# A 256-wide hybrid layer on 8 cores: block 0 of the first feed-forward computed in parts, the recurrence's state row on TensorE in four column groups, weights prepared earlier, and one load for the vectors and the convolution's weights

**Profile.** How to read it: one execution, slowest core, us unless ns; L and a number is a source line. 1 busy time by engine, 2 the same in 40 slices (tenths; PEclk the granted TensorE clock), 3 DMA queues, 4 the chain that set the end, 5 groups by cost and what they waited for, 6 DMA issues and landing times.

```text
span 108.6 us, 1983 instructions; the slowest of 8 cores (108.1 to 108.6 us)
## 1 busy us (share of the span) xinstructions
PE 100.0 (92%) x634; PEld 86.5 (80%) x634; DVE 79.1 (73%) x279; ACT 66.6 (61%) x175; POOL 44.7 (41%) x113
## 2 busy tenths in 40 slices
PE   6979769999999999999999999997988999999890
PEld 6979658888786688888798898865757999999790
DVE  0098933988897699769688995897867779777351
ACT  4002030979971666988898787457478788787700
POOL 6504267878887534040341432243270440342200
PEclk9999999999999999999999999999999999999999
DMA  2789999999600000000000000000000000000112
GB/s 91 126 333 315 303 252 330 310 325 358 223 2 0 0 0 3 6 0 3 0 0 0 6 0 0 0 0 0 0 0 6 0 0 0 0 3 6 48 48 97
DMA packets 3998, 8.68 MB, mean 80 GB/s; under 512 B 586, under 2 KB 1108, under 8 KB 3732
## 3 DMA queue, kind: packets, MB, share of 16 engines
q1 hardware_dynamic: 3988, 8.56, 25.1%
HBM read 8.03 MB, written 0.52 MB: 79 GB/s over the span
## 4 chain that ended last, share of the span: by engine, by line
PE 65%; DVE 13%; ACT 9%; POOL 5%; DMA 4%; issue 2%; POOLq 0%; SPq 0%; DVEq 0%
PE XA L614 7%; PE T L543 6%; PE BB L568 5%; PE A L347 5%; PE A L359 4%; PE BB L572 4%; DMA vec<-vectors 4%; PE T L347 3%; POOL rstd L911 3%; ACT NRM L721 3%; DVE X L1274 3%; PE A L463 2%; PE XA L359 2%; PE XB L359 2%; DVE NRM L1048 2%; ACT SQ L791 2%
## 5 line engine op out<-in xcount | busy, mean ns | idle before, releaser
L917 POOL TENSOR_TENSOR rstd<-ss,mhalf 128x1 f32<-128x1 f32 x24 | 14.9, 634 | 30.5 <-ACT SQ L791 30.5
L911 POOL TENSOR_TENSOR rstd<-ve,mhalf 128x1 f32<-128x1 f32 x16 | 9.3, 587 | 18.2 <-ACT NRM L721 12.9
L814 ACT ACTIVATE G<-T,vec,gam 128x256 f32<-128x256 f32 x24 | 12.2, 561 | 4.2 <-PE T L543 4.2
L543 PE MATMUL T<-ident,NRM 128*128 128x128 f32 x48 | 9.4, 294 | 1.0 <-ACT NRM L799 0.7
L721 ACT ACTIVATE NRM<-X,sbias 128x256 f32<-128x256 f32 x12 | 6.1, 506 | 6.8 <-DVE sbias L1030 6.5
L1017 DVE CAST GH<-G 128x256 fp32r<-128x256 f32 x20 | 5.9, 294 | 5.1 <-ACT G L814 4.8
L543 PEld LDWEIGHTS T<-ident,NRM 128*128 128x128 f32 x48 | 5.0, 140 | 4.4 <-ACT NRM L799 3.8
L568 PE MATMUL BB<-GH,W 128*128 128x256 f32 x48 | 7.7, 283 | 0.0
L1020 DVE TENSOR_TENSOR GL<-G,GH 128x256 fp32r<-128x256 f32 x20 | 7.5, 419 | 0.0
L614 PE MATMUL XA<-CT,BN 128*128 128x256 f32 x32 | 7.5, 382 | 0.0
L642 PE MATMUL T<-SQ 128*128 128x128 f32 x40 | 6.3, 332 | 1.0 <-DVE SQ L1318 1.0
(11 more groups left out here) (261 smaller groups left out, 288.7 us busy)
## 6 DMA issues: line engine op xcount, KB each, us to landing
QI<-q SPq DMA_DIRECT2D x6, 256.0 KB, 13.9
WF<-scales SPq DMA_DIRECT2D x6, 256.0 KB, 14.2
BN<-lru_b SPq DMA_DIRECT2D x1, 1024.0 KB, 10.8
CT<-lru_c SPq DMA_DIRECT2D x1, 1024.0 KB, 13.1
X<-x SPq DMA_DIRECT2D x2, 256.0 KB, 4.7
WFOLD<-w_fold SPq DMA_DIRECT2D x1, 512.0 KB, 6.2
WGATE<-w_gates SPq DMA_DIRECT2D x1, 512.0 KB, 7.2
WP<-w_p SPq DMA_DIRECT2D x2, 256.0 KB, 7.8
```

Of the source, the lines that this page charges most:

```text
L543: ins = pe.transpose(T[:, c, (t % TPP) * P:(t % TPP + 1) * P], NRM[:, t, c * P:(c + 1) * P], ident[:])
L814: act.activation(G[j][:, c], T[:, c, 0:PT], ACT.Gelu, scale=gam[:, b, c:c + 1], bias=col(V_BET + b, c)).then_inc(g_done, 1)
L911: pool.tensor_tensor(rstd[:, t:t + 1], ve[:, t:t + 1], mhalf[:], ALU.pow).then_inc(ln_rstd, 1)
L917: pool.tensor_tensor(rstd[:, t:t + 1], ss[:, t:t + 1], mhalf[:], ALU.pow).then_inc(ff_rstd, 1)
```

**Old kernel.**

- time, median of 2 runs: 111.28 us (111.06 to 111.5)
- the profiled execution's own time: 110.6 us
- its span in the trace: 108.6 us (cores 108.1 to 108.6)
- PE busy in the span: 100.0 us (92%)
- DVE, ACT, POOL busy: 79.1, 66.6, 44.7 us
- chain that ended last: PE 65%, DVE 13%, ACT 9%, POOL 5%, DMA 4%, issue 2%

**Computes.**

```python
x = x + attn_a(layernorm(x), ...)       # LN1: gelu(x Wp1 + bp1) * RGLRU(relu(conv(x Wp2 + bp2))), then Wp3
x = x + ffn(layernorm(x), ...)          # LN2: three blocks of two quantised 256x256 linears
x = x + attn_b(layernorm(x), ...)       # LN3: one step of a linear recurrence
x = x + ffn(layernorm(x), ...)          # LN4: the same six linears again

# ffn, weights dequantised: w = (q / 7.5 - 1) * scale + lora_b @ lora_a
for blk in range(3):
    y = gelu(layernorm(h @ w[2*blk].T + b[2*blk]))
    h = h + y @ w[2*blk+1].T + b[2*blk+1]

# attn_b, state x_re, x_im of 512 values, the same for every token
xn = lam * x_state + gammas * (u @ B.T)          # complex
y = 2 * Re(xn @ C.T) + u @ D.T
```

**Patch.**

- Block 0 of the first feed-forward is computed in parts like the other blocks (its plain fp32 matmuls are gone). The high and low parts of weights 0 and 1, made before in the stretch from LN3 to LN4, are now made ahead of that block, and weight 0 is centred as its parts are made. The other weights are scaled and made whole earlier.
- The state is written into every 32nd column of a zeroed tile, and TensorE multiplies it with CT in eight matmuls, four column groups of 32 wide, ahead of LN2's transposes. ScalarE copies the result, the row of ones adds up the columns, and the split of the row is finished before the first feed-forward's second pair. The eight steps on VectorE are gone.
- The vectors travel in the same load as the convolution's two weights. Their own load is gone, and what reads them now waits for that one. LN1 of the first pair is ahead of it on VectorE, and its transposes are ahead of the folding on PE; its copies are on ScalarE. The warm-up has 15 matmuls and not 20.
- The convolution's output is written ahead of the last steps of the exponential chains; the load of weight 1 is ahead of CT.
- Around LN3 the orders of sums, copies and transposes differ; the copy of the last tile is on VectorE.

```diff
@@ -79,9 +79,9 @@
 COPIED = (3, 2, 4, 5)
-CENTRED_LATE = (2, 4)
+CENTRED_LATE = (0, 2, 4)
 CHAIN = (5, 0, 6, 0, 0, 0)
-WARM_UP = 20
+WARM_UP = 15
 def build_program(nc):
@@ -89,9 +89,8 @@
     x_d = dram("x", [P, NT, D])
-    vec_d = dram("vectors", [P, VW])
     rows_d = dram("bias_rows", [NROW - 1, D])
-    wfold_d = dram("w_fold", [P, 2, KC, D])
+    fold_vec_d = dram("w_fold_vectors", [P, 2 * KC * D + VW])
     wp1_d = dram("w_p1", [P, KC, D])
...
@@ -131,7 +130,9 @@
         W = sb("W", [P, NW, 2, KC, D], F32R)
-        WFOLD = sb("WFOLD", [P, 2, KC, D])
+        FOLDVEC = sb("FOLDVEC", [P, 2 * KC * D + VW])
+        WFOLD = FOLDVEC[:, 0:2 * KC * D].rearrange("p (a k d) -> p a k d", a=2, k=KC)
+        vec = FOLDVEC[:, 2 * KC * D:]
         WP1 = sb("WP1", [P, KC, D])
...
@@ -179,7 +179,7 @@
         root_eps = sb("root_eps", [P, 1])
-        st = sb("st", [P, 2, SC])
+        st = sb("st", [P, 2 * SC, RANK])
         st_out = sb("st_out", [P, D])
...
@@ -291,11 +292,11 @@
         def parts_of_weight(i):
-            return (i - 2) % NLIN + 1
+            return i + 1
         def gn(use, b, j):
-            return NPAIR * (ffn(use, b) - 1) + j
+            return NPAIR * ffn(use, b) + j
         def nh(use, b, j):
...
@@ -309,8 +310,7 @@
             pair(0)
-            sy.dma_start(vec[:], vec_d).then_inc(ld["vec"], 16)
-            sy.dma_start(WFOLD[:], wfold_d).then_inc(ld["fold"], 16)
+            sy.dma_start(FOLDVEC[:], fold_vec_d).then_inc(ld["fold"], 16)
             pair(1)
...
@@ -324,11 +324,12 @@
             ff_weight(0)
+            ff_weight(1)
             sy.wait_ge(rows_zero, 1)
...
             sy.dma_start(CT[:], c_d).then_inc(ld["c"], 16)
-            for i in range(1, NLIN):
+            for i in range(2, NLIN):
                 ff_weight(i)
...
@@ -384,10 +385,8 @@
                     pe.wait_ge(ln_norm, NT * r + t + 1)
-                    if r == LN2 and t >= TPP:
-                        pe.wait_ge(n_hi, NT * LN2 + KC)
-                    elif r == LN4 and t >= TPP:
-                        pe.wait_ge(n_lo, KC)
+                    if into_h and t >= TPP:
+                        pe.wait_ge(n_lo, KC * (NPAIR * (r == LN4) + 1))
                     elif r == LN3 and t >= TPP:
...
@@ -469,7 +467,7 @@
                 elif (use, b, j) == (0, 0, 1):
-                    pe.wait_ge((lru_done, wf_done)[i], 1)
+                    pe.wait_ge((lru_done, lrow_ready)[i], 1)
                 elif b == 0:
...
@@ -481,23 +479,13 @@
                 ln = NT * (LN2, LN4)[use]
-                if (use, b, j) == (0, 0, 0):
-                    pe.wait_ge(wf_done, 1)
-                elif j == 0 and (use == 0 or b == 0):
+                if use == 0 and j == 0:
                     pe.wait_ge(wf_hi, parts_of_weight(2 * b))
...
                     ffa_row(use, b, j, i)
-                if (use, b) == (0, 0):
-                    for i in range(TPP):
-                        for k in range(KC):
-                            pe.wait_ge(n_hi, ln + KC * j + k + 1)
-                            ins = pe.matmul(out[i], H[j][:, k, i * P:(i + 1) * P], WF[0][:, k, :], start=False, stop=(k == KC - 1))
-                        ins.then_inc(a_mm, 1)
-                    return
-
                 def high_share(i, k):
...
@@ -547,17 +535,7 @@
             def ffb(use, b, j):
                 f = ffn(use, b)
-                if (use, b) == (0, 0):
-                    if j == 0:
-                        pe.wait_ge(wf_done, 2)
-                    for m in range(KC):
-                        for k in range(KC):
-                            pe.wait_ge(g_done, KC * (NPAIR * f + j) + k + 1)
-                            ins = pe.matmul(h_bank(j, m), WF[1][:, k, m * P:(m + 1) * P], G[j][:, k, :],
-                                            start=False, stop=(k == KC - 1), skip_group_check=True)
-                        ins.then_inc(b_mm, 1)
-                    return
-                if j == 0 and (use == 0 or b == 0):
+                if use == 0 and j == 0:
                     pe.wait_ge(wf_hi, parts_of_weight(2 * b + 1))
...
@@ -616,12 +594,21 @@
+            def state_columns():
+
+                pe.wait_ge(state_done, 1)
+                pe.wait_ge(wf_done, 1)
+                for n in range(2 * SC):
+                    g = n % (P // RANK)
+                    ins = pe.matmul(XB[g * RANK:(g + 1) * RANK, 0, :], st[:, n, :], CT[:, n // SC, n % SC, :],
+                                    start=(n < P // RANK), stop=(n >= P // RANK), skip_group_check=True)
+                ins.then_inc(state_mm, 1)
+
             def state_row():
-                pe.wait_ge(x_done, NT + TPP)
                 pe.wait_ge(state_sum, 1)
                 pe.wait_ge(id_zero, 3)
-                pe.matmul(B[1][0:2 * LOW_ROW, 0:D], ones[:], st_out[:], start=True, stop=True).then_inc(lrow_mm, 1)
+                pe.matmul(XB[0:2 * LOW_ROW, 1, :], ones[:], st_out[:], start=True, stop=True).then_inc(lrow_mm, 1)
             def lru(t):
...
@@ -630,20 +617,22 @@
                     pe.wait_ge(x_done, NT + t + 1)
-                pe.wait_ge(n_hi, NT * LN3 + t + 1)
+                if t < NT - 1:
+                    pe.wait_ge(n_hi, NT * LN3 + t + 1)
+                else:
+                    pe.wait_ge(n_hi_fourth, 1)
                 for k in range(KC):
                     pe.matmul(lru_bank(t), H[t // TPP][:, k, t % TPP * P:(t % TPP + 1) * P], WD[:, k, :], start=(k == 0), stop=False)
-                pe.wait_ge(lrow_ready, 1)
                 add_row(lru_bank(t), R_LRU, first=False, last=True).then_inc(l_mm, 1)
...
                 pe.matmul(T[:, 0, 0:P], SQ[:, 0, 0:P], SQ[:, 0, 0:P], start=True, stop=True)
+            pe.wait_ge(consts, 1)
+            turn_norm(LN1, 0)
             fold_conv(0)
             fold_conv(1)
-            pe.wait_ge(consts, 1)
-            turn_norm(LN1, 0)
             fold_conv_bias()
...
@@ -660,8 +649,10 @@
             project3(1)
+            state_columns()
             turn_norm(LN2, 0)
             fold_lru(1, 0)
+            state_row()
             def last_layer(use):
...
@@ -671,10 +662,7 @@
                     ffb_tokens_begin(use, 1, i)
-                ffb_tokens_end(use, 1, (0,))
-                if use == 0:
-                    turn_norm(LN3, 0, (0,))
-                ffb_tokens_end(use, 1, (1,))
+                ffb_tokens_end(use, 1, (0, 1))
             def feed_forward(use):
...
@@ -690,11 +678,10 @@
             feed_forward(0)
-            state_row()
-            turn_norm(LN3, 0, (1,))
+            turn_norm(LN3, 0)
             for t in tiles(0):
                 lru(t)
-            turn_norm(LN3, 1)
+                turn_norm(LN3, 1, (t,))
             for t in tiles(1):
...
@@ -726,12 +713,13 @@
                     act.wait_ge(ln_turn, NT * r + t + 1)
-                    act.activation(H[j][:, :, i * P:(i + 1) * P], norm_bank(r, t), ACT.Identity).then_inc(n_hi, 1)
+                    last_of_three = r == LN3 and t == NT - 2
+                    act.activation(H[j][:, :, i * P:(i + 1) * P], norm_bank(r, t), ACT.Identity).then_inc(n_hi, 1 + last_of_three)
             def h_start_high(r, j, c):
                 act.wait_ge(ln_turn, NT * r + TPP * (j + 1))
-                act.activation((H if r == LN2 else HH)[j][:, c], h_bank(j, c), ACT.Identity).then_inc(n_hi, 1)
+                act.activation(HH[j][:, c], h_bank(j, c), ACT.Identity).then_inc(n_hi, 1)
             def conv_out(j):
@@ -782,6 +770,11 @@
+            def lru_row_high():
+                act.wait_ge(lrow_mm, 1)
+                act.wait_ge(id_zero, 3)
+                act.activation(lrow[0:2 * LOW_ROW], XB[0:2 * LOW_ROW, 1, :], ACT.Identity).then_inc(lrow_high, 1)
+
             def ff_squares(use, b, j):
@@ -814,14 +807,15 @@
+            norm_copy(LN1, 0)
             act.wait_ge(fold_mm, KC)
             act.activation(WC[:], flat3(B[0]), ACT.Identity).then_inc(conv_copied, 1)
+            conv_out(0)
             norm_copy(LN1, 1)
-            conv_out(0)
+            gate_tanh_a(0)
             conv_out(1)
...
             act.activation(small[:, M_LMOD], logs[:, Z_NU], ACT.Exp, scale=-1.0).then_inc(lmod, 1)
-            gate_tanh_a(0)
             gate_tanh_x(0)
...
@@ -834,12 +828,18 @@
                 lora_copy(i)
+            weight_high(0)
             ln_squares(LN2, 0)
...
                 lora_copy(i)
+            weight_high(1)
+            act.wait_ge(state_mm, 1)
+            act.activation(st_out[:], XB[:, 0, :], ACT.Identity).then_inc(state_sum, 1)
             for c in range(KC):
                 h_start_high(LN2, 0, c)
+            lru_row_high()
             ln_squares(LN2, 1)
+            weight_high(2)
             act.wait_ge(bias_sum, 1)
             def ffn_layers(use):
@@ -847,13 +847,11 @@
                         if (use, b, j) == (0, 0, 0):
-                            ff_norms(use, b, j, (0,))
-                            weight_high(2)
```

(160 more changed lines are left out.)

**Predicted.** Bound by PE nearly throughout, by latency through the other engines at the start and between LN3 and LN4. Gains of 0.6 (left at block 0), 0.6 (block 0) and 1.1 (LN3 to LN4) sum to 2.3: 109.0 us, range 107.3 to 111.0.

**After the run.** The edit cost 1.6% of the run time.

The change made the kernel slower: 112.5 us (median of 11 runs, 111.79 to 114.14) against 110.63 us for the kernel before beside it (10 runs). The ratio is 1.0164, 95% interval 1.0128 to 1.0199, or 1.8 us. The slowest core's span in the trace went from 108.6 to 110.0 us, by 1.4 us; the traced execution of the kernel after is its fastest one (111.79 us).

A forecast was written before the change was run, and what follows sets the result against it.

The forecast's parts named there:

- The start: Up to the gates: LN1 first and output ahead of the exponential chain start the gates near 13 us, winning about 2.2.
- Ahead of block 0: Before feed-forward block 0: 0.6 us left of 2.2; GpSimd and VectorE cap it, state matmuls and ones cost PE 1.3.
- GpSimd's chain for the state: Ahead of LN2's roots in GpSimd's queue: ends only 0.5 to 1 us earlier than 35.66 us, capping the gain.
- Block 0 in parts: First feed-forward's block 0: four linears in parts save 1.2 us, waits for new splits give back half, leaving 0.6.
- LN3 to LN4: Between LN3 and LN4: no low part of weight 1, no state row split and new orders win 1.1 us.
- The rival that I had named: State matmuls: column groups don't overlap, 3.4 us not 0.9; VectorE's splits delay block 0; 112.3 us; over 2% slower: 0.06.
- The falling clock: At the start, within the rival: the shorter warm-up may lower the clock, slower than 112.3 us; over 2% slower: 0.06.

The follow-up runs named there:

- the three edits together: The kernel after with weight 5 whole a half-step earlier, the state row back on VectorE and the first pair's sums ahead of weight 0: ratio 1.0095.

**Why the prediction was wrong.**

The prediction was 109.0 us, 2.3 us faster; by the ratio the kernel became 1.8 us slower, 112.5 against 110.63 us. Of these 4.1 us between forecast and result, the traces put 1.5 in a wait for one weight that the prediction did not have, 1.25 ahead of block 0 of the first feed-forward, 0.9 in that block and 0.1 between LN3 and LN4; the rest was not located on the timeline, but the start is a candidate, as said below.

**The main cause of the slower kernel was not in the prediction at all: a wait for weight 5.** The change scales weight 5 one half-step later on VectorE and makes it whole one half-step later, behind the low part of weight 4 (a half-step is the work on one pair of tiles in one block). ScalarE's queue still has weight 5's high part ahead of the activations that PE needs next. So ScalarE waited 1.34 us for VectorE, and PE 1.46 us for ScalarE. With only these two steps put back to where they had been, the kernel took a ratio of 1.0027 [1.0000, 1.0054] to the kernel before instead of 1.0164 [1.0128, 1.0199]: 1.4 of the 1.6 points. The diff had both lines, and the prediction read "weights earlier" and looked at the weights that moved forward, not at the one that moved back. The Trainium skill, "TensorE: Matmul & The Clock Gate", section "Architectural detail: the array is 16× 32×32, not 1× 128×128", says that ScalarE and VectorE work off their queues strictly in order. The trace agrees: the next activation came at 59.11 us, behind the late high part, though the matmuls that it reads had ended at 58.3 us.

**The start was to win 2.2 us and won 1.3.** The mechanism was right (statistics no longer behind the vectors' chains, output ahead of the exponential chain), the term was mis-sized. The gates started at 13.89 and not at 13 us. The sum let folding, copy and convolution take 4.0 us and end at 12.2, that is, begin at 8.2; they began at 8.60 us, behind transposes that had to wait for x until 5.65 us on the slowest core, and took 4.6 us. The cores now differ too: the gates start at 12.71 to 13.89 us over the eight cores, before at 14.71 to 15.15, and the slowest core makes the time. In the traces of the six experiments, which all have this start, the slowest core's gates began at 14.17 to 14.81 us, so the traced 1.3 us is at the good end of what the start wins.

**Ahead of block 0 the loss was 1.9 us and not 1.6.** From the LoRA matmuls to block 0's first row it took 12.60 us before and 14.51 to 14.99 after. The prediction had the direction and named what would cap the gain (the state matmuls, GpSimd's chain, VectorE's queue), but it subtracted from a start gain that was 1 us too large, so block 0 was to begin 0.6 us early and began 0.65 us late. It also expected GpSimd's chain for the state 0.5 to 1 us earlier; the chain ended 0.56 us later (36.22, before 35.66 us), as the work that feeds it now stands behind the convolution's output on VectorE, and it began at 15.02 and not at 14.27 us. What that alone costs was not measured. Several queues hold this stretch one behind the other. With the state row back on VectorE about 1.5 us of PE work were gone, and block 0 came only 0.85 us sooner, because PE then stood waiting behind GpSimd's chain. With the first pair's sums moved ahead of weight 0 the third projection ended 0.66 us sooner and nothing was won, as the state matmuls then waited for GpSimd. With GpSimd's chain cut short, on top of weight 5 earlier, the state row on VectorE and the sums first, LN2's transposes came 0.3 to 1.0 us sooner, and then ScalarE's queue held them, with weight 0's high part ahead of LN2's squares. That cut also made the kernel 1.0 us faster, but in part because no core's clock fell any more.

**Block 0 in parts was to save 0.6 us, and the block cost 0.3.** The passes have the forecast size (six in 0.71 us), but two waits take the gain. The first is that of PE for the other engines. From the block's first row to the transposes of its second pair PE was busy for 8.95 of 8.95 us in the kernel before, for 8.74 of 9.32 us after, and for 9.16 of 9.25 us in the kernel after with block 0 plain. So the parts take 0.4 us of work from PE there and add 0.5 us of waiting; the prediction had let the new waits give back only half of the saving. The second it did not have at all: it priced the state row by its matmuls on PE, and not by its copy and split on ScalarE. The split's high part stands ahead of the squares of LN2's second pair and waits 1.65 us for PE, so those squares began 2.5 us after their input was ready. With the state row back on VectorE, and block 0 still in parts, they began 0.5 us after it, and the same stretch of the block took 8.82 us. That edit also takes away the wait of PE's second pair for the split, so the 0.5 us are the state row's, and how much of them is the queue's alone is not shown. The parts are still worth having here, for what they take away around the block: with block 0 plain the ratio was 1.0302, 1.4 points worse, of which 0.6 us lie ahead of it (weight 0 must be centred first) and 0.7 us between LN3 and LN4.

**LN3 to LN4 was right.** I expected 1.1 us; from the transposes of block 1's second pair to those of the second feed-forward it went from 24.23 to 23.21 us, by 1.0. Both moves are needed for it: with the state row back it took 24.07 us, and with the parts of weights 0 and 1 made there again 23.94.

The rival that I had named, column groups that don't overlap, did not come true in its mechanism: the eight state matmuls took 1.07 us and not 3.4. That its time, 112.3 us, lies near the measured 112.5 is chance. The falling clock that it also named did appear, but behind waits of PE and not behind the warm-up. With the late weight put back the kernel still was no faster than before (1.0027): the 1.3 us of the start and the 1.0 us of LN3 and LN4 pay for the 2.2 us that are lost ahead of and in block 0.

**What to carry to other kernels.**

When a diff moves work in a queue, list for every moved item both what it now lets through and who has it next in a queue of its own; an item moved back by a half-step can cost its whole delay if another engine's queue has it ahead of urgent work. The same list is due for every new item: the state row's split was cheap on ScalarE and dear for what stood behind it. A stage in which PE is busy throughout can turn into one that waits for the round through the other engines as soon as its matmuls get shorter: compare the stage's length between two of its own landmarks with and without the edit. A stretch held by several queues in turn can give little or nothing for one fix.

**What the runs showed of the hardware that I had not expected.**

Waits of PE of 1.5 to 1.8 us were followed by a fall of the granted clock on single cores, and the slowest core carried it into the time. In the kernel with block 0 plain, cores 2 and 3 had a wait of 1.46 us ahead of the transposes of block 1's second pair and then a clock of 0.57 and 0.60 in 60.2 to 64.0 us; the other six cores had the same wait and kept their clock. The way to the next transposes took 5.4 us on these two cores and 4.1 us on the others, so the fall cost 1.3 us. How often a core's mean clock came down to 0.98 differs between the kernels: in 3 of 12 executions of the kernel after, in 2 of 10 with weight 5 earlier, in 2 of 4 with block 0 plain, in all 5 with the three edits together, in none of 10 when GpSimd's chain was also cut short, and in none of 4 with the state row back and none of 4 with the sums first. Why one core falls and its neighbour with the same wait does not, no run shows. In the kernel with weight 5 earlier one core was without work for 1.46 us ahead of the gates, at 14.45 us. Its second pair of x had come late: VectorE waited for it until 9.88 us, with the convolution's output behind in its queue. The LoRA matmuls then came at 28.39 us where the other cores had 24.94 to 26.15. Its stretches, core 1:

```profile
8.00:12.00 4.00, 4.00 (x23) 3.40 (x21) 2.60 (x16) 1.00 (x3) 1.02 (x2) 1.00 1.00 287
12.00:14.40 2.40, 0.92 (x5) 0.40 (x4) 2.31 (x19) 1.02 (x3) 0.05 (x1) 1.00 1.07 328
14.40:19.80 5.40, 5.35 (x17) 4.46 (x18) 2.07 (x17) 0.84 (x2) 3.31 (x12) 0.68 0.97 302
```

A clock of 0.5 of full speed is the lower of the two levels, 1.2 and 2.4 GHz; the mean of 0.57 is mostly that. The kernel before had a clock of 1.000 on all eight cores of its trace. So a wait of PE can cost more than its own length.
